# Layer 2's neighbour sum from gathered bf16 parts instead of f32 rows

## The diff under test

`l2_nodes` splits each f32 row into three bf16 parts (high, middle, low, each the rounding of what the ones above it leave over), each with a column beside it (1, 0, 0), and stores rows of 388 bf16 values, 776 B, where rows of 528 B were stored. ScalarE makes two copies of each group of four blocks for that, VectorE two subtractions. In `l2_edges` the one-hots of a half are bf16 and come from one broadcast compare of bf16 column numbers with f32 places; each tile takes one bf16 matmul of 387 columns; for four pairs at a time one VectorE operation adds up the three parts out of PSUM, and four additions put them into `agg`. Beside it, eight phases of the kernel take their semaphores from `PhaseSemaphores`, which clears them and puts a barrier of all engines at the end of each phase.

```diff
 SLOTS = NT * P
 W = 132
 ROW = D + W
+W3 = 3 * (D + 1) + 1
 NPX = NTX // 2
 QC = NPX // P
 UNUSED = NPX - -(-E // (2 * P))
...
+    table3 = dram("node_rows_in_parts", (NP, W3), BF16)
...
             l1_finish(nc, c, ins, table1, running, last_pairs)
-            l2_nodes(nc, c)
-            l2_edges(nc, c, blk_a)
+            l2_nodes(nc, c, table3)
+            l2_edges(nc, c, blk_a, table3)
             l2_finish(nc, c, ins)

...
     sb = lambda shape, dt=F32: es.enter_context(nc.sbuf_tensor(fresh("buf"), shape, dt))
-    sem = lambda: es.enter_context(nc.semaphore(fresh("sem")))
+    sem = PhaseSemaphores(nc)
+    es.callback(sem.give_back)
     tab = c["tab"]
...
-def l2_nodes(nc, c):
+def part_of(rows, k):
+
+    return rows[:, :, k * (D + 1):k * (D + 1) + D]
+
+
+def l2_nodes(nc, c, table3):

     es = ExitStack()
     sb = lambda shape, dt=F32: es.enter_context(nc.sbuf_tensor(fresh("buf"), shape, dt))
-    sem = lambda: es.enter_context(nc.semaphore(fresh("sem")))
-    tab = c["tab"]
-    f = tab[:, :, 0:D]
+    sem = PhaseSemaphores(nc)
+    es.callback(sem.give_back)
+    f = c["tab"][:, :, 0:D]
     with es:
-        st = NodeStats(sb, sem)
-        dve_chain, stats, rectified, filled, stored = (sem() for _ in range(5))
-        rows = c["table"].rearrange("(b p) w -> p b w", p=P)
+        st, parts, left = NodeStats(sb, sem), sb([P, NB, W3], BF16), sb([P, NB, D])
+        dve_chain, stats, rectified, high, low_left, middle, split, filled, stored = (sem() for _ in range(9))
+        rows = table3.rearrange("(b p) w -> p b w", p=P)
+        STORE = 3
         with nc.Block() as block:
             @block.sync
             def _(sp):
                 sp.wait_ge(filled, 1)
-                for first in range(0, NB, KB * 2):
-                    end = min(first + KB * 2, NB)
-                    sp.wait_ge(rectified, end)
-                    sp.dma_start(rows[:, first:end], tab[:, first:end, :]).then_inc(stored, 16)
-                sp.wait_ge(stored, 16 * -(-NB // (KB * 2)))
+                for g in range(0, len(GROUPS), STORE):
+                    end = min(g + STORE, len(GROUPS))
+                    a, b = GROUPS[g][0], sum(GROUPS[end - 1])
+                    sp.wait_ge(split, end)
+                    sp.dma_start(rows[:, a:b], parts[:, a:b, :]).then_inc(stored, 16)
+                sp.wait_ge(stored, 16 * -(-len(GROUPS) // STORE))
+
+            @block.gpsimd
+            def _(pool):
+                nc.gpsimd.memset(parts[:, :, D:D + 1], 1.0)
+                nc.gpsimd.memset(parts[:, :, 2 * D + 1:2 * D + 2], 0.0)
+                nc.gpsimd.memset(parts[:, :, 3 * D + 2:W3], 0.0).then_inc(filled, 1)

             @block.scalar
             def _(act):
                 ln_sqrt(nc, act, st, 1)
                 act.wait_ge(stats, 1)
-                for b in range(NB):
-                    nc.scalar.activation(f[:, b, :], c["x"][:, b, :], ACT.Relu, bias=st.nmr[:, b:b + 1], scale=st.rstd[:, b:b + 1]).then_inc(rectified, 1)
+                for g in range(len(GROUPS) + 1):
+                    if g < len(GROUPS):
+                        first, count = GROUPS[g]
+                        for b in range(first, first + count):
+                            last = nc.scalar.activation(f[:, b, :], c["x"][:, b, :], ACT.Relu, bias=st.nmr[:, b:b + 1], scale=st.rstd[:, b:b + 1])
+                        last.then_inc(rectified, 1)
+                        act.wait_ge(rectified, g + 1)
+                        nc.scalar.copy(part_of(parts, 0)[:, first:first + count], f[:, first:first + count]).then_inc(high, 1)
+                    if g:
+                        first, count = GROUPS[g - 1]
+                        act.wait_ge(low_left, g)
+                        nc.scalar.copy(part_of(parts, 1)[:, first:first + count], left[:, first:first + count]).then_inc(middle, 1)

             @block.vector
             def _(dve):
@@ -1648,22 +1677,31 @@
                 ch.link(stats_of_block(nc, st, NB - 1, c["x"][:, NB - 1, :]))
                 stats_done(nc, dve, ch, st)
                 dve.sem_inc(stats, 1)
-                nc.vector.memset(tab[:, :, D:W], 1.0).then_inc(filled, 1)
-
-
-def l2_edges(nc, c, blk):
+                for g in range(len(GROUPS) + 1):
+                    if g < len(GROUPS):
+                        first, count = GROUPS[g]
+                        dve.wait_ge(high, g + 1)
+                        nc.vector.tensor_tensor(left[:, first:first + count], f[:, first:first + count], part_of(parts, 0)[:, first:first + count], ALU.subtract).then_inc(low_left, 1)
+                    if g:
+                        first, count = GROUPS[g - 1]
+                        dve.wait_ge(middle, g)
+                        nc.vector.tensor_tensor(part_of(parts, 2)[:, first:first + count], left[:, first:first + count], part_of(parts, 1)[:, first:first + count], ALU.subtract).then_inc(split, 1)
+
+
+def l2_edges(nc, c, blk, table3):

     es = ExitStack()
     sb = lambda shape, dt=F32: es.enter_context(nc.sbuf_tensor(fresh("buf"), shape, dt))
     sem = PhaseSemaphores(nc)
     es.callback(sem.give_back)
-    agg, R = c["agg"], 4
-    assert NH % R == 0
+    agg, R, U = c["agg"], 4, 4
+    UNITS = PAIRS // U
+    assert NH % R == 0 and UNITS == 2
     with es:
-        stage, rows, oh = sb([P, R, HALF], I32), sb([P, R, HALF, W]), sb([P, 2, HALF, P])
-        locs = sb([P, 2, HALF])
-        psA = es.enter_context(nc.psum_tensor(fresh("psum"), [P, 2, 3, 512], F32))
-        staged, gathering, picked, hot, summed, added = (sem() for _ in range(6))
+        stage, rows, oh = sb([P, R, HALF], I32), sb([P, R, HALF, W3], BF16), sb([P, 2, HALF, P], BF16)
+        iota, sums = sb([P, P], BF16), sb([P, 2, U, D + 1])
+        psA = es.enter_context(nc.psum_tensor(fresh("psum"), [P, 2, U, 512], F32))
+        staged, gathering, numbered, hot, summed, joined, added = (sem() for _ in range(7))
         got = [sem() for _ in range(R)]
         with nc.Block() as block:
             @block.gpsimd
@@ -1671,13 +1709,13 @@
                 for h in range(R):
                     pool.wait_ge(staged, h + 1)
                     pool.sem_inc(gathering, 1)
-                    gather_half(nc, pool, c["table"], stage[:, h], rows[:, h], got[h], W)
+                    gather_half(nc, pool, table3, stage[:, h], rows[:, h], got[h], W3)
                 with pool.Fori(1, NH // R) as i:
                     for h in range(R):
                         pool.wait_ge(staged, R * i + (h + 1))
-                        pool.wait_ge(summed, R * i + (h + 1 - R))
+                        pool.wait_ge(summed, UNITS * R * i + (UNITS * (h + 1 - R)))
                         pool.sem_inc(gathering, 1)
-                        gather_half(nc, pool, c["table"], stage[:, h], rows[:, h], got[h], W)
+                        gather_half(nc, pool, table3, stage[:, h], rows[:, h], got[h], W3)

             @block.scalar
             def _(act):
@@ -1694,40 +1732,48 @@
                     for h in range(R):
                         pe.wait_ge(hot, R * i + (h + 1))
                         pe.wait_ge(got[h], 256 * i + 256)
-                        sum_pairs(nc, psA[:, h % 2], oh[:, h % 2], rows[:, h], D + 1).then_inc(summed, 1)
+                        for u in range(UNITS):
+                            pe.wait_ge(joined, UNITS * R * i + (UNITS * h + u + 1))
+                            for q in range(U):
+                                for k in range(2):
+                                    t = 2 * (U * u + q) + k
+                                    last = nc.tensor.matmul(psA[:, u, q, 0:W3 - 1], oh[:, h % 2, t, :], rows[:, h, t, 0:W3 - 1], start=(k == 0), stop=(k == 1))
+                            last.then_inc(summed, 1)

             @block.vector
             def _(dve):
-                def pick(half, b):
-                    nc.vector.tensor_copy(locs[:, b], c["loc"][:, bass.ds(half * HALF, HALF)]).then_inc(picked, 1)
-
-                def hot_of(n, b):
-                    dve.wait_ge(picked, n + 1)
-                    for t in range(HALF):
-                        last = nc.vector.tensor_scalar(oh[:, b, t, :], c["iota"][:], locs[:, b, t:t + 1], None, ALU.is_equal)
-                    last.then_inc(hot, 1)
-
+                def hot_of(half, b):
+                    nc.vector.tensor_tensor(oh[:, b], bc(iota[:].unsqueeze(1), [P, HALF, P]),
+                                            bc(c["loc"][:, bass.ds(half * HALF, HALF)].unsqueeze(2), [P, HALF, P]), ALU.is_equal).then_inc(hot, 1)
+
+                dve.sem_inc(joined, 2)
                 nc.vector.memset(agg[:], 0.0).then_inc(added, 1)
-                pick(0, 0)
+                nc.vector.tensor_copy(iota[:], c["iota"][:]).then_inc(numbered, 1)
+                dve.wait_ge(numbered, 1)
                 hot_of(0, 0)
-                pick(1, 1)
                 with dve.Fori(0, NH // R) as i:
                     for h in range(R):
                         n = R * i + h
```

(13 more changed lines are left out.)

## The program it belongs to

```python
h = jnp.maximum(_layernorm(x, axis=-1), 0.0)
x = x + _L2_gnn_ref(h, edge_index, ...)

def _L2_gnn_ref(x, edge_index, Wl, bl, Wr, br):
    tgt = edge_index[0]
    nbr = edge_index[1]
    agg_sum = jax.ops.segment_sum(x[nbr], tgt, num_segments=n)
    deg = jax.ops.segment_sum(jnp.ones((edge_index.shape[1],), x.dtype), tgt, num_segments=n)
    agg = agg_sum / jnp.maximum(deg, 1.0)[:, None]
    out = jax.nn.relu(x @ Wl + bl + agg @ Wr + br)
    norm = jnp.linalg.norm(out, axis=1, keepdims=True) + 1e-06
    return out / norm
```

## Baseline

| | |
|---|---|
| time, median of 3 runs | 11753.73 us (11752.99 to 11755.23) |
| profiled execution: time / span | 11757.97 us / 11756.1 us |
| busy: POOL / DVE / PE / ACT | 7457.3 (63%) / 6484.3 (55%) / 6087.8 (52%) / 1735.3 (15%) us |
| layer 2, its nodes | from about 6953.7 to 6990 us of the span |
| layer 2, its edges | from about 6990 to 9205 us of the span |
| busy from 7020 to 9201 us: POOL / DVE / PE / ACT | 1623.73 / 609.31 / 636.77 / 21.79 us |
| DMA in that stretch | 26% busy share, 53 GB/s |

### Profiler output for the unedited kernel

One profiled execution on the slowest core, in us unless ns is written; L12 is line 12 of the kernel. 1 busy time (PEld: TensorE's weight loads), 2 busy tenths in 40 slices (PEclk: granted clock), 3 DMA queues, 4 the chain that ended last, 5 costly groups with the idle time before them and its releaser, 6 DMA issues. The chain is left out here.

```text
span 11756.1 us, 142164 instructions
## 1 busy us (share of the span) xinstructions
PE 6087.8 (52%) x36068; PEld 5562.7 (47%) x36069; DVE 6484.3 (55%) x23110; ACT 1735.3 (15%) x3540; POOL 7457.3 (63%) x7813
## 2 busy tenths in 40 slices
PE   0004444444344445888888732323222388888895
PEld 0004334333244444666666622222222288888885
DVE  5983222222477776666777642222222477777775
ACT  0002222222222223222222210000000100000000
POOL 0006777777655554777777727777777277777773
PEclk5556666666666667999999966666666666666665
DMA  0305554554433333555555552222222334333435
GB/s 20 126 11 156 156 158 156 156 158 157 146 89 89 94 91 108 150 150 149 151 150 153 146 87 54 54 54 54 54 54 53 44 100 107 108 106 106 108 106 85
DMA packets 1209208, 1249.74 MB, mean 106 GB/s; under 512 B 265655, under 2 KB 992268, under 8 KB 1208928
## 3 DMA queue, kind: packets, MB, share of 16 engines
q0 software_dynamic: 248832, 577.29, 20.0%
q1 hardware_dynamic: 957068, 668.72, 20.0%
q10 hardware_dynamic: 3156, 2.29, 0.1%
HBM read 842.78 MB, written 404.91 MB: 106 GB/s over the span
## 5 line engine op out<-in xcount | busy, mean ns | idle before, releaser
L945 POOL DMA_INDIRECT buf<-node_rows,buf x3456 | 3341.8, 967 | 1197.2 <-issue 1052.6
L1404 POOL DMA_INDIRECT buf<-node_rows_ln,buf x1728 | 1733.4, 1003 | 566.3 <-issue 494.0
L616 POOL DMA_INDIRECT edge_rows_by_src<-buf x1728 | 1687.7, 977 | 552.0 <-issue 526.4
L959 PE MATMUL psum<-buf 128*128 128x129 f32 x3456 | 643.5, 371 | 1604.8 <-DMA buf<-node_rows,buf 1604.8
L959 PEld LDWEIGHTS psum<-buf 128*128 128x128 f32 x3456 | 625.2, 284 | 1623.1 <-issue 1185.6
L969 DVE TENSOR_TENSOR agg<-agg,psum 128x129 f32 x864 | 251.3, 291 | 1581.6 <-PE psum L959 1474.0
L1039 POOL TENSOR_SCALAR buf<-buf 128x128 f32<-128x128 f32 x880 | 688.2, 797 | 643.2 <-PE psum L1089 611.6
L975 PE MATMUL psum<-buf 128*128 128x128 f32 x1728 | 388.6, 384 | 1254.4 <-DVE buf L938 1254.3
L975 PEld LDWEIGHTS psum<-buf 128*128 128x128 f32 x1728 | 312.1, 203 | 1274.7 <-issue 1274.7
L717 DVE COPY buf<-buf 128x32 int32<-128x32 int32 x108 | 20.1, 186 | 1466.8 <-DMA buf<-records_by_dst 1466.6
L2064 PE MATMUL psum<-buf 128*128 128x5 f32 x3456 | 752.8, 355 | 45.5 <-ACT buf L2041 45.5
(11 more groups left out here) (325 smaller groups left out, 12192.6 us busy)
## 6 DMA issues: line engine op xcount, KB each, us to landing
buf<-edge_rows_by_src SPq DMA_DIRECT2D x114, 1056.0 KB, 7.8
buf<-edge_rows_by_src SPq DMA_DIRECT2D x110, 1024.0 KB
buf<-in_edge_attr SPq DMA_DIRECT2D x864, 128.0 KB
running_weighted_sums<-buf SPq DMA_DIRECT2D x108, 544.0 KB, 3.6
buf<-loc_rows_by_src SPq DMA_DIRECT2D x110, 512.0 KB, 5.1
buf<-loc_rows_by_dst SPq DMA_DIRECT2D x110, 512.0 KB, 5.7
running_sums<-buf SPq DMA_DIRECT2D x108, 512.0 KB, 3.3
buf<-node_rows,buf POOLq DMA_INDIRECT x3456
```

Of the source, the lines that this page charges most:

```text
L616: nc.gpsimd.indirect_dma_start(rows, bass.IndirectOffsetOnAxis(ap=at[:, h, t:t + 1], axis=0), st[:, h, t, :], None).then_inc(scattered[h], 16)
L945: nc.gpsimd.indirect_dma_start(rows[:, t, 0:used], None, table, bass.IndirectOffsetOnAxis(ap=stage[:, t:t + 1], axis=0)).then_inc(sem, 16)
L959: last = nc.tensor.matmul(ps[:, q // 3, (q % 3) * W:(q % 3) * W + width], oh[:, 2 * q + s, :], rows[:, 2 * q + s, 0:width], start=(s == 0) ...
L1404: nc.gpsimd.indirect_dma_start(xn[:, j, t, :], None, table1, bass.IndirectOffsetOnAxis(ap=stage[:, j // 4, at:at + 1], axis=0)).then_inc(g ...
```

## Expected

GpSimd issuing layer 2's gathers was taken as the bound. Terms: +18 us longer `l2_nodes`, +4 barriers, -13 dropped copy, -2 shorter tail, together +7 us, giving 11761 us, range 11738 to 11805.

## Measured

New time over old: 1.0131, so slower.

| | before | after |
|---|---|---|
| time, median (runs) | 11754.48 us (6) | 11912.24 us (6) |
| ratio, 95% interval | | 1.0131 [1.0118, 1.0144] |
| profiled execution: time / span | 11757.97 / 11756.1 us | 11900.25 / 11898.5 us |

What follows compares the result with a forecast made beforehand.

Steps and rivals of the forecast that it cites:

- GpSimd's gathers pace the stage, so cheaper work elsewhere gives nothing: Layer 2's edges: 1,728 gathers at 1.257 us, about 2,172 us; cheaper other work shortens only the tail, by about 2 us.
- Rows of 776 instead of 528 B cost nothing: Layer 2's gathers: larger rows get no cost, since a scatter of 1,040 B rows took 977 ns in a busier stage.
- `l2_nodes` gets 18 us longer: Before layer 2's gathers: ScalarE's two copies of 13 groups add 16 us, plus 2 us of handover.
- Eight barriers, 4 us: At the ends of eight phases: each new barrier put at 0.5 us, adding 4 us.
- Dropping the copy of places gives back 13 us by shorter gathers: Layer 2's edges: without that small copy, 1,728 gathers go from 952 to 944 ns, saving about 13 us.
- The gather of 1.07 us: Layer 2, kernel before: gather seen beside the copy of places, neighbours 0.94 us; the sign for the 13 us saving.
- The new compare runs beside the gathers, because one operand stays f32: Layer 2's edges: VectorE's 2,048-element compare takes 2.7 us a half, inside 20 us of gathers, and holds none.
- the way to about 11920 us: Layer 2's edges: compare or reduction holds a gather every half, 108 x 1.2 to 2 us; slower by over 0.2% given 0.25.
- a gather of 2.16 us: Trace of the kernel before: gather taken as held by an all-bf16 compare of 2,048 elements in 0.75 us.
- the f32 one-hots: Layer 2's edges before: said to leave gathers near them at 0.95 us, so the new compare would too.

## Looking back

### Why the prediction was wrong

The kernel became slower by 158 us, to 11912.24 from 11754.48 us (ratio 1.0131). The main cause is the new one-hot: VectorE makes the 16 one-hots of a half in one operation of 2.29 us that reads both inputs from SBUF, and the gather that GpSimd starts during it is done only 0.82 us after it ends, instead of 0.95 us after its own start. It happens once in every half, for 1.15 us on average, 124 us in all. GpSimd's gathers are what this stage is made of, 1,728 of them with 0.30 us of issue in between and no other waits, so each microsecond of hold is one of the kernel: 1,728 gathers went from 952 to 1029 ns, +132.5 us. With that compare added to the kernel before and nothing else, the time rose by 139 us, to 11894.72. With the compare's one input moved to PSUM, at the same 2.28 us a time, it was 11760.5, no difference that can be measured. With the rest of the change kept and only the one-hots made tile by tile again, the time was 11784.8.

Point by point:

- **GpSimd's gathers pace the stage, so cheaper work elsewhere gives nothing.** Right: their idle time for issue is unchanged, 0.30 us each, and with half as many matmuls, and far fewer compares, the pace was still theirs.
- **Rows of 776 instead of 528 B cost nothing.** Right, or nearly: with short compares the wider rows were gathered at 958 ns against 952. The trace of that run divides the 6 ns: gathers that start beside no VectorE operation took 950 ns, against 948 before, and the 269 that start in one of the new additions, which read `agg` and the sums from SBUF both, took 975, where those in the old additions, with one input in PSUM, took 949. So about 2 ns are left to the rows and 4 ns go to the additions.
- **`l2_nodes` gets 18 us longer.** Right: 18.6 us, from 37.4 to 56.0 us up to the first gather.
- **Eight barriers, 4 us.** Not seen: all stretches outside layer 2's nodes and edges together became 4.0 us shorter, which is less than the same code varies by from one execution to another.
- **Dropping the copy of places gives back 13 us by shorter gathers.** Wrong, and read off the wrong operation. The gather of 1.07 us starts at 7064.12, while VectorE is still at the f32 one-hots; the copy begins only at 7064.87. In the whole stage before, the 14 gathers that start in that copy took 0.95 us on average, the 257 that start in a one-hot 0.98. So the copy cost nothing that dropping it could give back.
- **The new compare runs beside the gathers, because one operand stays f32.** This is the step that failed, and it carries most of the miss: the holds came to 124 us, and the forecast gave them none. The mechanism had been named, as the way to about 11920 us, and given up for a trait that doesn't protect: a compare of 2,048 bf16 elements in 0.75 us stood beside a gather of 2.16 us, and the prediction took the all-bf16 type for the reason. Two inputs in SBUF are enough, whatever the type and the speed: the new compare does 0.89 elements a nanosecond, near the 0.74 of this kernel's f32 additions (512 in 0.69 us), and far from the 2.7 of the compare that took 0.75 us. Nor did the f32 one-hots leave the gathers alone, as the prediction had it: those that start in one took up to 1.07 us.

The trace of the kernel before had the rows that would have told. In layer 1's edges, plain f32 operations of two SBUF inputs hold gathers as well, and one of the same size with an input in PSUM doesn't; the timeline there:

```profile
6610.16 0.68 DVE L1531 TENSOR_TENSOR buf<-psum,buf 128x512 f32<-128x512 f32 x1
6610.43 0.94 POOL L1404 DMA_INDIRECT buf<-node_rows_ln,buf  x1 [0.30 <-issue]
...
6617.80 0.69 DVE L1517 TENSOR_TENSOR buf<-buf 128x512 f32<-128x512 f32 x1 [4.67 <-DMA buf<-node_rows_ln,buf]
6618.00 1.31 POOL L1404 DMA_INDIRECT buf<-node_rows_ln,buf  x1 [0.30 <-issue]
```

The second addition ends at 6618.49 and the gather 0.82 us later, at 6619.31, the same 0.82; the gather inside the first, which reads PSUM, took 0.94. Of the 234 gathers of layer 1 that start in an operation of the kind of the first, none took over 0.96; of the 120 that start in one of the second kind, 52 took over 1.15. It went unnoticed since an operation of 0.69 us holds a gather by 0.56 us at most (0.69 + 0.82 - 0.95) and meets only some of them, while one of 2.29 us holds it by up to 2.16 and nearly always meets one: a gather starts every 1.26 us. The f32 one-hots that the prediction leaned on read one tensor and a scalar for each partition, 0.2 us at a time, so that little of one is left for a gather to wait for.

The gather of 2.16 us was itself read as the work of one operation, and it is that of two. Behind the fast compare, which ends at 6626.82, stands the addition of two SBUF inputs:

```profile
6626.74 0.69 DVE L1517 TENSOR_TENSOR buf<-buf 128x512 f32<-128x512 f32 x1
```

The gather ends at 6628.27, which is 0.84 us after the addition (6627.43) and 1.45 us after the compare. Yet the fast compare, with one tensor input, holds gathers too: of the 99 that start in one, 26 ended 0.82 us after its end, 25 went on as this one through the addition behind it, and 48, all within 0.08 us of its start, were not held. So two inputs in SBUF are enough to hold a gather, but they are not the only way; what it is in an operation of one tensor input that holds one, its speed or its scalar for each partition in SBUF, no run separates.

The Trainium skill's page "GPSIMD Engine Reference", section "1. Specifications", says that GpSimd shares its SBUF interfaces with VectorE, and lists as what contends "DVE instructions in a 2-port perf mode or with two SBUF inputs". The runs agree with the second of these: 1035 ns a gather with both inputs in SBUF, 952 ns with one in PSUM. The first may be what holds gathers beside the fast compare; no run here shows it.

One piece of the 158 us stays open. The profiled executions differ by 142 us, and the other runs of the changed kernel are up to 16 us longer than its profiled one; which stage varies there is not known.

### What to carry to other kernels

Where GpSimd issues indirect DMAs back to back and sets the pace, a VectorE operation with two SBUF inputs is not free however idle VectorE is: its price is the chance that a gather starts in it times what is then left of it. One long operation was worse than four short ones of the same total (pieces of 512 elements gave back about 115 of the 158 us, for 0.2 us more of VectorE's time a half). How much cutting gives depends on how gathers and pieces fall in step: here most gathers happened to start at a piece's end, which another spacing need not give, and in layer 1 a quarter of the gathers that start in the 0.75 us compare waited for the operation behind it too. Moving one input to PSUM removed the price. Before forecasting such an operation, look in the timeline for gathers that start inside a similar one, and compare their end with its end and with the end of the next.

### What the runs showed of the hardware

- A gather is open to the hold at its start only. With the compare added to the kernel before, gathers that were 0.03 to 0.3 us old when it began took 0.94 to 0.97 us; one that starts while it runs, more than 0.05 us after its start, ends 0.82 us after it does.
- A reduction of 1.77 us that reads PSUM alone held no gather (at most 0.96 us for the 220 that start in one), and a memset of 5.45 us neither in the kernel before: gathers inside it took 0.95.
- Yet in every kernel here with a copy of 128 columns from f32 to bf16 queued behind that memset, the first gather of the stage took 6.7 to 6.8 us, until 0.83 us after the copy's end, though the copy itself lasted 0.16 us. The timeline of the changed kernel:

```profile
7006.77 6.83 POOL L948 DMA_INDIRECT buf<-node_rows_in_parts,buf  x1 [55.39 <-ACT buf L1723]
7007.24 5.45 DVE L1750 MEMSET agg<- 128x6468 f32 x1 [9.93 <-issue]
7012.61 0.16 DVE L1751 CAST buf<-buf 128x128 bf16<-128x128 f32 x1
```

It looks as if a queued operation can claim what the gather needs while the one in front of it still runs, as with the gather of 2.16 us that waited for the addition behind the compare. It costs 5.9 us once; no run separates it.
